# A recurrence interleaved with a mixture of experts: the high half of the state from high products alone, three preactivation banks, a filler floor of 14

**Profiler page.** The page is one execution under the profiler, slowest core; times in us unless marked ns, Lnnn a source line. Parts: engine busy times, 40 slices in busy tenths (PEclk is TensorE's granted clock), DMA queues, the critical chain, the costliest instruction groups (busy, mean ns, idle before and its releaser), DMA issues.

```text
span 911.7 us, 59198 instructions
## 1 busy us (share of the span) xinstructions
PE 840.6 (92%) x25693; PEld 809.1 (89%) x25693; DVE 455.3 (50%) x2586; ACT 510.1 (56%) x2875; POOL 151.7 (17%) x132
## 2 busy tenths in 40 slices
PE   7767677799999999999999999999999999998795
PEld 4555555699999999999999999999999999997794
DVE  4666676444444454545454444545454444547352
ACT  4676676445555565655555555655555555554353
POOL 1001000001212121211212121211112121213133
PEclk7555555599999999999999999999999999999898
DMA  5666666311111011111111111110111111111121
GB/s 153 172 169 184 165 178 176 130 28 22 34 19 37 16 40 20 28 25 17 40 19 37 16 36 20 36 20 17 39 18 37 19 29 20 31 19 33 26 32 22
DMA packets 35087, 49.68 MB, mean 54 GB/s; under 512 B 5616, under 2 KB 21488, under 8 KB 34800
## 3 DMA queue, kind: packets, MB, share of 16 engines
q1 hardware_dynamic: 26736, 36.26, 14.3%
q0 software_dynamic: 8096, 9.71, 7.0%
HBM read 35.57 MB, written 12.47 MB: 53 GB/s over the span
## 4 chain that ended last, share of the span: by engine, by line
PE 88%; ACT 5%; issue 2%; DMA 2%; DVE 2%; SPq 1%; POOLq 0%; DVEq 0%
PE bank L476 26%; PE bank L543 23%; PE bank L548 14%; PE bank L493 13%; PE bank L502 7%; ACT hi L697 4%; PE bank L459 1%; PE bank L451 1%; DMA out<-y_sb,place_now 1%; PE bank L389 1%; DMA arena<-w_all 1%; PE bank L420 1%; ACT w_hi L690 0%; DMA early<-xT 0%; ACT rows L641 0%
## 5 line engine op out<-in xcount | busy, mean ns | idle before, releaser
L697 ACT ACTIVATE hi<-bank 128x4 f16<-128x4 f32 x1024 | 178.6, 174 | 339.7 <-PE bank L548 333.6
L1006 DVE TENSOR_TENSOR lo<-bank,hi 128x4 f16<-128x4 f32 x1024 | 166.4, 163 | 401.0 <-ACT bank L698 392.2
L543 PE MATMUL bank<-hi,wh_hi 128*128 128x2 f16 x4096 | 252.6, 165 | 47.2 <-ACT hi L697 46.4
L543 PEld LDWEIGHTS bank<-hi,wh_hi 128*128 128x128 f16 x4096 | 205.1, 99 | 70.8 <-ACT hi L697 65.9
L548 PE MATMUL bank<-lo,wh_hi 128*128 128x2 f16 x4096 | 258.9, 167 | 0.0
L543 PE MATMUL bank<-hi,wh_lo 128*128 128x2 f16 x4096 | 245.6, 163 | 0.6 <-issue 0.6
L1167 POOL DMA_INDIRECT out<-y_sb,place_now x82 | 116.1, 1416 | 507.2 <-ACT y_sb L684 342.5
L502 PE MATMUL bank<-wh_hi 128*128 128x256 f16 (+3 forms) x738 | 183.1, 254 | 0.0
L543 PEld LDWEIGHTS bank<-hi,wh_lo 128*128 128x128 f16 x4096 | 177.9, 97 | 0.8 <-issue 0.7
L698 ACT ACTIVATE bank<-bank 128x4 f32<-128x4 f32 x1024 | 174.2, 170 | 0.0
L548 PEld LDWEIGHTS bank<-lo,wh_hi 128*128 128x128 f16 x4096 | 174.0, 98 | 0.1
(11 more groups left out here) (147 smaller groups left out, 1184.6 us busy)
## 6 DMA issues: line engine op xcount, KB each, us to landing
arena<-w_all SPq DMA_DIRECT2D x96, 256.0 KB, 2.8
xrow<-expert_rows SPq DMA_DIRECT2D x84, 66.0 KB
early<-xT SPq DMA_DIRECT2D x16, 128.0 KB, 2.7
out<-y_sb,place_now POOLq DMA_INDIRECT x82, 3.1
expert_rows<-pad SPq DMA_DIRECT2D x1, 528.0 KB, 7.4
expert_rows<-rows,slot POOLq DMA_INDIRECT x32
arena<-wh_in SPq DMA_DIRECT2D x1, 256.0 KB, 2.9
arena<-wx_in SPq DMA_DIRECT2D x1, 256.0 KB, 3.0
```

The lines of the kernel that those rows point to most:

```text
L543: pe.matmul(preact(i, tt)[:, B * m:B * m + B], w[:, k, m * P:(m + 1) * P], hi[:, pi, k, B * pt:B * pt + B], start=False, stop=False, skip_ ...
L697: act.activation(hi[:, i, :, B * tt:B * tt + B], src, ACT.Tanh, scale=1 / SCALE).then_inc(s_hi, 1)
L1006: v.tensor_tensor(lo[:, i, :, B * tt:B * tt + B], h32[:, 4 * (tt % 2):4 * (tt % 2) + 4].rearrange("p (c b) -> p c b", c=2), hi[:, i, :, B ...
```

**Old kernel.**

- time, median of 3 runs: 912.18 us (912.12 to 913.71)
- the profiled execution's own time: 913.43 us
- its span in the profile: 911.7 us
- TensorE busy / weight loads: 840.6 us (92%) / 809.1 us (89%)
- ScalarE busy / VectorE busy: 510.1 us (56%) / 455.3 us (50%)
- GpSimd busy: 151.7 us (17%)
- mean granted TensorE clock: 0.899

**Computes.**

```python
# a recurrence over 1024 steps, batch 2, width 256
xW = einsum('ntd,dh->nth', x, Wx) + b
h = tanh(xW[:, t] + h @ Wh)                      # for t in 0..1023, h0 = cond
# each h is a token (2048 in all) of a layer with 8 experts, 2 of them per token
logits = x_flat @ gate_w.T
top_v, top_i = top_k(logits, 2);  probs = softmax(top_v)
for each expert e:
    hidden = silu(x_flat @ wg[e].T) * (x_flat @ wu[e].T)      # 256 -> 1024
    acc += combine[e][:, None] * (hidden @ wd[e].T)           # 1024 -> 256
return x + acc
```

**Change tried.** The products of hi for step n + 1 are issued before the products of lo for step n. hi of a step is tanh of what its PSUM columns hold before the lo products come in; the full tanh comes after them, and lo is still the difference. Because columns of a bank are read for hi while the next step's are written, the preactivations lie in three banks and not two (the float32 tanh moves from PSUM to SBUF), and the input products for the next block are spread over 36 steps, not 24. The filler floor goes from 16 units to 14. Row turns come a step later, copies of rows start at step 5 of a block and not 4. The two scatters of a block are issued in separate steps, at phases 5 and 11 of the 24-step period, and the count follows the second by four steps.

```diff
-TURN_ROWS_AT = (2, 3)
-TANH_AT, RANK_AT, COUNT_AT, X_HI_AT = 12, 14, 26, 22
+TURN_ROWS_AT = (3, 4)
+TANH_AT, RANK_AT, X_HI_AT = 12, 14, 22
...
-UNITS, FIRST_UNITS, FIRST_STEPS = 16, 24, 6
+UNITS, FIRST_UNITS, FIRST_STEPS = 14, 24, 6
...
-ADD_AT = (16, 22)
+ADD_AT, SCATTER_AT = (16, 22), (5, 11)
...
     def rows_at(blk):
-        return [tt for tt in range(4, STEPS) if not busy_act(blk * STEPS + tt)][:4]
+        return [tt for tt in range(5, STEPS) if not busy_act(blk * STEPS + tt)][:4]
 
     def late(blk):
-        return max(0, rows_at(blk)[3] + 1 - RANK_AT)
+        return max(1, rows_at(blk)[3] + 1 - RANK_AT)
...
-    def scatter_step(blk):
-        return blk * STEPS + TICKS + 1 + late(blk)
+    def scatter_steps(blk):
+        n = blk * STEPS + TICKS + 1 + late(blk)
+        return [m for m in range(n, n + 2 * PERIOD) if (m - START) % PERIOD in SCATTER_AT][:2]
+
+    def count_step(blk):
+        return scatter_steps(blk)[1] + 4
...
     def counted(p):
         n = slice_step(p)
-        return max(0, sum(blk * STEPS + COUNT_AT < n for blk in range(1, NBLK)))
+        return sum(count_step(blk) < n for blk in range(1, NBLK))
...
+        h32 = sb("h32", [P, 8], F32)
...
-        xw = bank[0:2]
-        h32 = bank[2]
+        xw = bank[0:3]
...
-        def preact(i, t):
-            c = i * P + (t // 2) * 4
-            return xw[t % 2][:, c:c + 4]
+        def preact(n):
+            blk, t = divmod(n, STEPS)
+            c = blk % 2 * P + t // 3 * 2 * B
+            return xw[n % 3][:, c:c + 2 * B]
...
+            def hi_products(n):
+
+                blk, tt = divmod(n - 1, STEPS)
+                pe.wait_ge(s_hi, n + 1)
+                for w in (wh_hi, wh_lo):
+                    for m in range(2):
+                        for k in range(2):
+                            mm = pe.matmul(preact(n)[:, B * m:B * m + B], w[:, k, m * P:(m + 1) * P],
+                                           hi[:, blk % 2, k, B * tt:B * tt + B], start=False, stop=False,
+                                           skip_group_check=True)
+                mm.then_inc(s_zh, 1)
...
-                pe.wait_ge(s_hi, n + 1)
-                for w in (wh_hi, wh_lo):
-                    for m in range(2):
-                        for k in range(2):
-                            pe.matmul(preact(i, tt)[:, B * m:B * m + B], w[:, k, m * P:(m + 1) * P],
-                                      hi[:, pi, k, B * pt:B * pt + B], start=False, stop=False, skip_group_check=True)
+                if not last and tt in (2, 3, 4):
+                    pe.wait_ge(s_clr, 3 * blk + tt + 2)
+                if n + 1 < T:
+                    hi_products(n + 1)
+                else:
+                    pe.wait_ge(s_hi, T + 1)
                 pe.wait_ge(s_lo, n + 1)
...
+            def hi_of(n):
+
+                blk, tt = divmod(n, STEPS)
+                act.wait_ge(s_zh, n + 1)
+                src = preact(n).rearrange("p (c b) -> p c b", c=2)
+                act.activation(hi[:, blk % 2, :, B * tt:B * tt + B], src, ACT.Tanh, scale=1 / SCALE).then_inc(s_hi, 1)
+
             def step(blk, i, tt):
                 n = blk * STEPS + tt
                 p, o = pair_of(n)
+                if n + 1 < T:
+                    hi_of(n + 1)
                 act.wait_ge(s_pre, n + 1)
-                src = preact(i, tt).rearrange("p (c b) -> p c b", c=2)
-                act.activation(hi[:, i, :, B * tt:B * tt + B], src, ACT.Tanh, scale=1 / SCALE).then_inc(s_hi, 1)
-                act.activation(h32[:, 4 * (tt % 2):4 * (tt % 2) + 4], preact(i, tt), ACT.Tanh,
+                act.activation(h32[:, 4 * (tt % 2):4 * (tt % 2) + 4], preact(n), ACT.Tanh,
                                scale=1 / SCALE).then_inc(s_h32, 1)
...
-                if blk and n == scatter_step(blk):
-                    scatter_rows(blk)
+                if blk and n in scatter_steps(blk):
+                    scatter_rows(blk, scatter_steps(blk).index(n))
```

More of the change, by code:

```diff
@@ L73, in build @@
     BIG = 1.0e6
+    SEEDS = -(-STEPS // 3) * 2 * B
     FAR = 4 * E * REGION
@@ L139, in build @@
         b_sb = sb("b_sb", [P, 2], F32)
-        seed_cols = early[:, 4 * H:4 * H + P]
+        seed_cols = early[:, 4 * H:4 * H + SEEDS]
         seed = seed_cols.rearrange("p (t c b) -> p t c b", c=2, b=B)
@@ L239, in build @@
         s_xw = sem("xw_done")
+        s_zh = sem("hi_products_done")
         s_clr = sem("xw_seeded")
@@ L382, in _, with xw_mm, next_xw @@
         def _(pe):
-            def xw_mm(i, p, n):
+            def xw_mm(blk, r, n):
                 m, k = n // 6, n // 3 % 2
                 w, xpart = ((wx_hi, x_hi), (wx_hi, x_lo), (wx_lo, x_hi))[n % 3]
-                dst = xw[p][:, i * P:(i + 1) * P].rearrange("p (t c b) -> p t c b", c=2, b=B)[:, :, m, :]
-                mv = xpart[:, k, :].rearrange("p (t a b) -> p t a b", a=2, b=B)[:, :, p, :]
+                t0 = (r - blk * STEPS) % 3
+                steps = len(range(t0, STEPS, 3))
+                c = blk % 2 * P
+                dst = xw[r][:, c:c + P].rearrange("p (t c b) -> p t c b", c=2, b=B)[:, 0:steps, m, :]
+                mv = xpart[:, k, :].rearrange("p (t b) -> p t b", b=B)[:, t0:STEPS:3, :]
                 return pe.matmul(dst, w[:, k, m * P:(m + 1) * P], mv, start=False, stop=False, skip_group_check=True)
-            def next_xw(blk, i, tt):
+            def next_xw(blk, tt):
                 n = tt - x_hi_at(blk) - 2
@@ L395, in next_xw @@
                     pe.wait_ge(s_xlo, blk + 2)
-                if 0 <= n < 24:
-                    mm = xw_mm(1 - i, (tt + 1) % 2, n // 2)
-                    if n == 23:
+                if 0 <= n < 36:
+                    mm = xw_mm(blk + 1, (blk * STEPS + tt + 2) % 3, n // 3)
+                    if n == 35:
                         mm.then_inc(s_xw, 1)
@@ L536, in step @@
                 pi, pt = (i, tt - 1) if tt else (1 - i, STEPS - 1)
-                if not last and tt in (2, 3):
-                    pe.wait_ge(s_clr, 2 * blk + tt + 1)
-                pe.wait_ge(s_hi, n + 1)
-                for w in (wh_hi, wh_lo):
-                    for m in range(2):
-                        for k in range(2):
-                            pe.matmul(preact(i, tt)[:, B * m:B * m + B], w[:, k, m * P:(m + 1) * P],
-                                      hi[:, pi, k, B * pt:B * pt + B], start=False, stop=False, skip_group_check=True)
+                if not last and tt in (2, 3, 4):
[4 more added lines that the diff above has]
+                    pe.wait_ge(s_hi, T + 1)
                 pe.wait_ge(s_lo, n + 1)
@@ L547, in step @@
                     for k in range(2):
-                        mm = pe.matmul(preact(i, tt)[:, B * m:B * m + B], wh_hi[:, k, m * P:(m + 1) * P],
+                        mm = pe.matmul(preact(n)[:, B * m:B * m + B], wh_hi[:, k, m * P:(m + 1) * P],
                                        lo[:, pi, k, B * pt:B * pt + B], start=False, stop=False, skip_group_check=True)
@@ L554, in step @@
                 if not last:
-                    units += next_xw(blk, i, tt)
+                    units += next_xw(blk, tt)
                 if blk:
@@ L568, in _ @@
             pe.wait_ge(s_c, 1)
-            for p in range(2):
-                mm = pe.matmul(xw[p][:, 0:2 * P].rearrange("p (a c) -> p a c", a=2), all1[:],
+            for r in range(3):
+                mm = pe.matmul(xw[r][:, 0:2 * P].rearrange("p (a c) -> p a c", a=2), all1[:],
                                all1[:].unsqueeze(1).to_broadcast([P, 2, P]), start=True, stop=True,
@@ L578, in _ @@
             pe.wait_ge(s_xlo, 1)
-            pe.wait_ge(s_clr, 2)
-            for p in range(2):
+            pe.wait_ge(s_clr, 3)
+            for r in range(3):
                 for n in range(12):
-                    mm = xw_mm(0, p, n)
+                    mm = xw_mm(0, r, n)
             mm.then_inc(s_xw, 1)
@@ L585, in _ @@
             pe.wait_ge(s_cp, 5)
+            hi_products(0)
             for blk in range(NBLK):
@@ L731, in _ @@
             act.copy(hi[:, 1, :, P - B:P], h0[:]).then_inc(s_hi, 1)
+            hi_of(0)
             for blk in range(NBLK):
@@ L1008, in step @@
                                 hi[:, i, :, B * tt:B * tt + B], ALU.subtract).then_inc(s_lo, 1)
-                if tt < 2 and not last:
-                    v.tensor_copy(xw[tt % 2][:, (1 - i) * P:(2 - i) * P], seed_cols).then_inc(s_clr, 1)
+                if tt < 3 and not last:
+                    v.tensor_copy(xw[n % 3][:, (1 - i) * P:(1 - i) * P + SEEDS], seed_cols).then_inc(s_clr, 1)
                 if not last and tt == x_hi_at(blk) + 1:
@@ L1024, in step @@
                         route(1 - i, blk - 1, tick)
-                    if tt == COUNT_AT:
+                    if n == count_step(blk):
                         count(blk - 1)
@@ L1038, in _ @@
             v.tensor_scalar(wx_hi, wx_sb, SCALE, None, ALU.mult).then_inc(s_prep, 1)
```

(16 more changed lines are left out.)

**Predicted.** TensorE was taken to set the pace from step 208, the recurrence's loop before it. 912 - 38 (later steps) - 12 (first 208) + 9 (extra pair) = 871 us, stated as 870 us, range 858 to 882.

**Outcome.** Change in run time: -2.4%.

| | before | after |
|---|---|---|
| time, median | 912.18 us | 894.98 us (10 runs, 884.07 to 1035.62) |
| span of the profiled execution | 911.7 us | 888.9 us (its own time 890.68 us) |
| TensorE busy / weight loads | 840.6 / 809.1 us | 815.3 / 781.8 us |
| ScalarE / VectorE / GpSimd busy | 510.1 / 455.3 / 151.7 us | 540.9 / 463.7 / 154.9 us |

Three of the ten runs of the kernel after (916.96, 925.57 and 1035.62 us, mean granted clock 0.860, 0.849 and 0.682 where the others had 0.90; none of the ten before was like that) were disturbed, from a cause that is not known, and are left out of the ratio. It is 0.9759, 95% interval 0.9718 to 0.98, or about 890 us beside 912.18. That is 22 us faster; 42 were forecast.

What follows compares the result with a forecast made beforehand.

Steps and rivals of the forecast that it cites:

- the term for the later steps: From step 208 on: about 1.75 filler units fewer a step over 816 steps, 40 us at most, taken as -38 us.
- a price of 28 ns a unit: Later steps: TensorE never idle, so 12 recurrent products and 16 other units take 0.78 us, 28 ns each.
- the two loops of the recurrence: Later steps: the high half needs eight high products alone and has slack; the low half takes 0.71 to 0.73 us.
- The mechanism of the shorter step: Later steps: the floor falls from 16 units to 14, so TensorE has less work a step, at 28 ns a unit.
- The low loop: Lo products, full tanh, subtraction, back to TensorE: 0.71 to 0.73 us, just fits later; binds the first 208 steps, -12 us.
- the 2 us allowed for late steps: Later steps: 2 us taken off the gain for steps in which ScalarE or VectorE comes late.
- The extra pair: Dynamic loop: block 15's count moves behind pair 34's slice, so a second pair is likely needed; 9.2 us, chance about 0.55.
- The way to the other side: Later steps: low loop late, TensorE waits, clock falls to 0.50, steps 0.85 us, about 960 us; chance of slower 0.04.

**Why the kernel became 22 us faster and not 42.**

The main cause of the shortfall: TensorE ran out of code. Its code comes in packets of 16 KB, blocks of 256 instructions (128 weight loads with their matmuls). In the changed kernel there are 64 gaps, weight loads that start over 0.17 us after the one before where 0.03 is usual, and 55 of the 63 distances between them are, within 4 weight loads, a whole number of blocks. With an ordinary (median) step of 0.718 us it goes through 256 instructions in about 3.6 us, and where it had to wait for one block after another, the next was there 3.7 us after the last at the soonest. The waits at block ends cost some 24 us of the 48 that the shorter step was worth. With about 12% fewer TensorE instructions at the same columns (a variant that leaves out part of the experts' result), steps 208 to 1023 took 596.4 us; the changed kernel took 620.9, the one before 644.4.

Point by point:

- **The range was 858 to 882 us, the kernel took about 890.** The step that failed is the term for the later steps, -38 us for 816 steps. It measured 620.9 - 644.4 = -23.5 us. The forecast took TensorE's time from a price of 28 ns a unit and from the two loops of the recurrence, and put the loading of code at nothing: it held that TensorE is never idle in this stage. The question could be seen in the profile before: 199 instruction packets, 3.26 MB, about one for 128 weight loads and 128 matmuls, one every 3.91 us, each in flight for about 1.06 us. Counting packets against the new step, (128 / 25.7) x 0.718 = 3.58 us, would have asked the question, though only a trace with gaps tells where the limit lies.
- **Where that limit lies.** Where two gaps followed each other by one block, TensorE resumed 3.71 us after the last resume at the least in the changed kernel (36 cases, median 4.02) and 3.69 at the least in the old kernel with the filler in more instructions (38 cases, median 3.85). In the changed kernel, after a gap the wait to the next packet's start was 1.18 us, the packets took 1.09 us, and from the end of one to TensorE's going on after a gap it was 1.42 us, each a median of its own; they add up to 3.69 us, which is near the shortest time and not the median one. The other runs fit such a limit: by the ordinary step a block was wanted every 3.9 us in the kernel before (8 gaps), 3.78 with the new order and a floor of 16 (10 gaps), 3.63 with the old order and the filler in more instructions (72) and 3.58 in the changed kernel (64). The packets just ahead of a gap took 1.22 us in the median, the others 1.05, so a slow packet seems to be part of what decides at which block end TensorE waits. What makes it slow, why a packet starts 1.2 us into a block, and what the last 1.4 us are, no run shows.
- **Both directions were tried.** More instructions at the same columns in the old kernel, which has none of the new order: 22 us slower (934.44 against 912.35 us), its gaps at multiples of 128 weight loads. Fewer instructions at the same columns in the new one: 864.62 us and one gap for 64. A late low loop, ScalarE or VectorE can explain neither. The Trainium skill, page "Runtime: NRT & Kernel Launch", section "Instruction fetch mechanics", says that an engine's code comes in 16 KiB blocks of 256 instructions, fetched by the sequencer over its own queue. The trace agrees: 163 packets of 16 KB in the later steps, gaps at multiples of 256 instructions. The same section of the Trainium skill calls the cost of a block end "mostly hidden"; here it was up to 0.9 us at one end and some 24 us in all, and the measurement decides.
- **The mechanism of the shorter step was right, its size too small.** The step was to shrink by two units of filler at 28 ns, 0.056 us; the ordinary step fell from 0.782 to 0.718 us, by 0.064. With the floor at 16 units and the rest of the change in place the step was 0.762 us: the order alone earned 0.02 us a step (644.4 to 631.5 us in all), since the old one held TensorE for the subtraction in the midst of its products. The two units of filler then earned 0.044 us a step, but only 631.5 - 620.9 = 10.6 us in all, where the variant with fewer instructions got to 596.4 us, 35 us less. So two errors pulled opposite ways: the stage would have given 48 us without the waits for code, 10 more than forecast, and gave 23.5 with them.
- **The low loop was right.** The way of lo from its products over the full tanh and the subtraction back to TensorE was forecast at 0.71 to 0.73 us; it measures 0.71 in a later step and 0.73 in the first stage, and there it sets the step: 155.7 us for 166.3, -10.6 where -12 was forecast. In the later stage it fits only just, as forecast, but the 2 us allowed for late steps were too few. In the median step TensorE loaded for the lo products 0.054 us after the subtraction's end, where it had 0.094 us with a floor of 16, and it did so 0.112 us behind the first of the last four hi loads, where 0.100 was enough with a floor of 16. About 0.01 us a step over 816 steps is an estimated 10 us, inside the 0.718 us of the ordinary step. It fits that the two units earned 0.044 and not 0.056 us a step, and a floor below 14 would then earn little; no run shows that.
- **The extra pair was right.** The count for block 15 comes behind the slice of pair 34, and the dynamic loop ran once more: 84 additions for 82, the tail 101.9 us for 91.0, +10.9 where 9.2 was forecast. With a chance of 0.55 given, that it came says little for the forecast; that it comes from the moved count is shown. With the scatters and the count put back alone there were 82 additions, a tail of 91.1 us, and 881.94 us in all.
- **The way to the other side** was a clock that falls to half because TensorE waits. In the profiled execution it waited (2% of 184 to 780 us) and the granted clock stayed at 1.00, so it did not come there. No run was made to test it further.

Sum by stages: +0.6 (start) - 10.6 - 23.5 + 10.9 = -22.6 us, against 911.7 - 888.9 = 22.8.

**What to carry to other kernels.**

When one engine's instructions are short, count them as well as their work: the page's instruction packets give the blocks, and the time of a block in the new schedule is to be set against the shortest in which a block has come. In this case filler was best in few wide instructions (the same columns in more of them cost 22 us), and where a step gets shorter without losing instructions, part of the gain may be lost to code loading. Before moving a count or a flag later in a static schedule, list the consumers that it passes: one slice, passed by two steps, cost a whole extra pair here.

**What the runs showed of the hardware.**

- A block of TensorE's code (256 instructions, 16 KB) came every 3.91 us nearly without waits (kernel before), and 3.69 and 3.71 us were the shortest in which one came behind another when both had to be waited for, in two kernels of different order. Gaps in the changed kernel were 0.17 to 0.87 us long, start to start, and did not come at each block: 64 gaps for 163 blocks, and 22.3 us in all beyond the usual distance.
- Where the view of waits shows the gaps they bear "issue", at whatever line the block ends: in the changed kernel at the recurrence, the experts' products, the turns and the filler alike.
